# A four-layer kernel: its last feed-forward layer unrolled with int16 rounding, and its weights transposed inside the second attention

**Trace summary.** The page is one execution under the profiler, slowest core; times in us unless marked ns, Lnnn a source line. Parts: engine busy times, 40 slices in busy tenths (PEclk is TensorE's granted clock), DMA queues, the critical chain, the costliest instruction groups (busy, mean ns, idle before and its releaser), DMA issues. The chain is left out here.

```text
span 1070.0 us, 18547 instructions
## 1 busy us (share of the span) xinstructions
PE 740.9 (69%) x4973; PEld 548.8 (51%) x4978; DVE 676.3 (63%) x2415; ACT 466.7 (44%) x1221; POOL 530.6 (50%) x528
## 2 busy tenths in 40 slices
PE   4898898888864724399999997654565466635726
PEld 3565566565543513288888786544543344424213
DVE  3667776777574889655655665244657776672674
ACT  2766666666651210044344343211354544435664
POOL 2445655565563100277777777604867777400004
PEclk9999898889896955599999999977768778886877
DMA  9111011100003710078778879977522333100002
GB/s 250 51 50 51 6 46 49 49 0 2 1 2 118 229 59 20 25 195 238 232 227 240 233 230 182 123 142 224 162 84 84 94 94 90 54 1 0 0 0 79
DMA packets 88007, 107.41 MB, mean 100 GB/s; under 512 B 14416, under 2 KB 77328, under 8 KB 87952
## 3 DMA queue, kind: packets, MB, share of 16 engines
q0 software_dynamic: 15360, 48.25, 19.3%
q1 hardware_dynamic: 72592, 58.50, 17.6%
HBM read 76.84 MB, written 29.88 MB: 100 GB/s over the span
## 5 line engine op out<-in xcount | busy, mean ns | idle before, releaser
L1082 POOL DMA_INDIRECT e_xg<-normed_rows,e_ids x192 | 183.8, 957 | 62.7 <-issue 52.7
L221 POOL TENSOR_TENSOR a_prob<-a_prob,a_rtot 128x1024 f32<-128x1024 f32 x64 | 121.1, 1893 | 133.6 <-DVE a_rtot L554 133.6
L1665 POOL DMA_INDIRECT c_yg<-expert_rows,slot_u x128 | 129.6, 1013 | 37.6 <-issue 37.6
L1193 DVE TENSOR_SCALAR e_y<-e_ps_y,e_weight 128x256 f32<-128x256 f32 x192 | 83.1, 479 | 81.5 <-PE e_ps_y L1157 50.2
L293 ACT ACTIVATE a_prob<-a_prob,a_ntop 128x256 f32<-128x256 f32 x256 | 126.4, 497 | 16.9 <-DVE a_ntop L550 16.9
L1146 PE MATMUL e_ps_h<-e_xgT,e_wsel 128*128 128x128 f32 x768 | 99.8, 285 | 23.8 <-DVE e_wsel L1178 15.8
L1146 PEld LDWEIGHTS e_ps_h<-e_xgT,e_wsel 128*128 128x128 f32 x768 | 92.6, 197 | 39.8 <-issue 22.0
L1113 ACT ACTIVATE e_hT<-e_ps_h 128x256 f32<-128x256 f32 x96 | 36.8, 383 | 141.6 <-PE e_ps_h L1146 141.6
L1108 ACT ACTIVATE e_xgT<-e_ps_x 128x512 f32<-128x512 f32 x96 | 52.3, 595 | 102.2 <-PE e_ps_x L1134 100.4
L546 DVE CUSTOM_DVE_ANT_0 a_prob<-a_ps_s,a_mbias 128x256 f32<-128x256 f32 x256 | 92.8, 418 | 4.4 <-PE a_ps_s L412 2.8
L1157 PE MATMUL e_ps_y<-wdown,e_hT 128*128 x384 | 93.0, 386 | 0.0
(11 more groups left out here) (280 smaller groups left out, 1470.7 us busy)
## 6 DMA issues: line engine op xcount, KB each, us to landing
expert_rows<-e_y SPq DMA_DIRECT2D x48, 512.0 KB
wup<-in_L_ffn_W_up_dram SPq DMA_DIRECT2D x16, 512.0 KB, 5.3
wdown<-in_L_ffn_W_down_dram SPq DMA_DIRECT2D x4, 2048.0 KB, 8.8
e_xg<-normed_rows,e_ids POOLq DMA_INDIRECT x192, 3.8
a_ctxb<-in_ctx_dram SPq DMA_DIRECT2D x8, 256.0 KB
normed_rows<-r_xn SPq DMA_DIRECT2D x8, 256.0 KB, 2.6
c_ctxb<-in_ctx_dram SPq DMA_DIRECT2D x2, 1024.0 KB, 7.2
c_yg<-expert_rows,slot_u POOLq DMA_INDIRECT x128, 2.8
```

The costliest lines, as they stand in the source:

```text
L221: nc.gpsimd.tensor_tensor(prob[:, i % 4], prob[:, i % 4], r, ALU.mult).then_inc(normed, 1)
L1082: nc.gpsimd.indirect_dma_start(xg[:, k, j, :], None, XN, bass.IndirectOffsetOnAxis(ap=ids[:, half, k * U + j:k * U + j + 1], axis=0)).then ...
L1193: ins = nc.vector.tensor_scalar(y[:, k % 2, 2 * p + i, :], ps_y[2 * (k % 2) + p][:, i, :], weight[:, k, 2 * p + i:2 * p + i + 1], None, AL ...
L1665: nc.gpsimd.indirect_dma_start(yg[:, k, t, j, :], None, Y, bass.IndirectOffsetOnAxis(ap=slot_u[:, b * TB + t, j:j + 1], axis=0)).then_inc( ...
```

**Starting point.**

| what | value |
|---|---|
| time, median of 3 runs | 1073.0 us (1071.23 to 1077.7) |
| the profiled execution's own time | 1072.16 us |
| its span in the profile | 1070.0 us |
| mean granted TensorE clock | 0.844 of full speed |
| VectorE busy over the span | 676.3 us (63%) |
| TensorE busy over the span | 740.9 us (69%) |
| ScalarE, GpSimd busy | 466.7 us (44%), 530.6 us (50%) |

**Task.**

```python
def _L1_ffn_ref(x, clip_x, clip_down, w_gate, w_up, w_down):   # x: (8,256,256); w_gate, w_up: (704,256); w_down: (256,704)
    def _act_fake_quant(x, clip_factor):
        scale = sigmoid(clip_factor) * max(abs(x)) / 127        # one number over the whole tensor
        return clip(round(x / scale), -128, 127) * scale
    def _weight_fake_quant(w):
        scale = max(abs(w), axis=1, keepdims=True) / 127        # one number for each row
        return clip(round(w / scale), -128, 127) * scale
    xq = _act_fake_quant(x, clip_x[0])
    gate = einsum('bsh,ih->bsi', xq, _weight_fake_quant(w_gate))
    up = einsum('bsh,ih->bsi', xq, _weight_fake_quant(w_up))
    h = _act_fake_quant(silu(gate) * up, clip_down[0])
    return einsum('bsi,hi->bsh', h, _weight_fake_quant(w_down))
```

**Change tried.**

1. Weights. Their maxima, scales and integers are made by VectorE in batches 1 to 6 of the second attention, one step in each, where before the scales were made in batch 7 and the integers at the end of it. Five of the nine groups of transposes are made in PSUM banks of the second attention behind the last scores and brought out by VectorE; the other four follow the last output projection, and ScalarE brings them out.
2. Rounding. A write to int16 rounds; the clip reads int16 and writes bf16. Nothing is added to x or h. The transposes of x are bf16.
3. x. The first two pairs of token tiles are made ahead of the products, the others between them.
4. h. The scale of up goes into H with the product, so that one number scales all of h. The maxima are taken two blocks at a time between the products, a block or two behind.
5. The down stage runs over 8 steps of 256 tokens instead of 4 of 512. The last additions are shared by GpSimd (steps 0, 2, 4, 6) and VectorE (the others); the last step is stored in two halves.
6. All loops of the layer are unrolled. gate has three buffers instead of two, ps_u three.

```diff
+def weight_step(nc, dve, m, keep, step):
     ...
+    if step in (0, 1):
+        nc.vector.tensor_reduce(keep["wtop"][:, step, :], wgu[:, step], AX.X, ALU.max, apply_absolute_value=True)...
+    if step == 2:
     ...                       # reduce of wd; wscale, dscale, winv, dinv
+    if step in (3, 4):
     ...                       # integers of w_gate or w_up, six operations
+    if step == 5:
     ...                       # integers of w_down, two operations
 def last_layer(nc, a, keep, out):
+        xi = sb("d_xi", [P, 2, 2, D], I16)
+        xb = sb("d_xb", [P, 2, 2, D], BF16)
-        gate = sb("d_gate", [P, 2, N])
+        gate = sb("d_gate", [P, 3, N])
-        hq = sb("d_hq", [P, KI, B * S], BF16)
+        hi = sb("d_hi", [P, 2, KI, M], I16)
+        hq = sb("d_hq", [P, 3, KI, M], BF16)
         @block.scalar
-            with act.Fori(0, NT) as t:
-                for k in range(KI):
     ...
+            nc.scalar.activation(warm[:], sig[:, 0:1], ACT.Silu).then_inc(m["warm_set"], 1)
+            x_T(0)
+            x_T(1)
+            x_int(3)
             act.wait_ge(m["sgu_done"], 1)
+            for i, (t, k) in enumerate(tiles):
+                act.wait_ge(m["gates"], i + 1)
+                if i >= 3:
+                    act.wait_ge(m["h_done"], i - 2)
+                nc.scalar.activation(gate[:, i % 3], ps_g[i % 2][:], ACT.Silu, scale=sgu[:, 0, k:k + 1])...
+                if i % 2 == 1 and i // 2 + 2 < NM:
+                    x_T(i // 2 + 2)
+                if i % 2 == 0 and i // 2 + 4 < NM:
+                    x_int(i // 2 + 4)
+            act.wait_ge(m["rh_done"], 1)
+            nc.scalar.activation(hi[:, 0, 3:KI], H[:, 3:KI, 0:M], ACT.Copy, scale=rh[:, 0:1])...
+            for s in range(1, NM):
+                if s >= 2:
+                    act.wait_ge(m["hq_done"], s - 1)
+                nc.scalar.activation(hi[:, s % 2], H[:, :, s * M:(s + 1) * M], ACT.Copy, scale=rh[:, 0:1])...
         @block.vector
-                    nc.vector.tensor_tensor(H[:, k, bass.ds(t * N, N)], gate[:, k % 2], ps_u[k % 2][:], ALU.mult)...
-                wait_alone(dve, m["h_done"], KI * (t + 1), m["dve_apart"])
-                nc.vector.tensor_reduce(htop[:, :, bass.ds(t, 1)], H[:, :, bass.ds(t * N, N)], AX.X, ALU.max, ...
+            for i, (t, k) in enumerate(tiles):
+                dve.wait_ge(m["ups"], i + 1)
+                dve.wait_ge(m["silu_done"], i + 1)
+                nc.vector.scalar_tensor_tensor(out=hs, in0=ps_u[i % 3][:], scalar=sgu[:, 1, k:k + 1], in1=gate[:, i % 3],
+                                               op0=ALU.mult, op1=ALU.mult).then_inc(m["h_done"], 1)
+                if i % 2 == 0 and i // 2 + 3 < NM:
+                    x_clip(i // 2 + 3)
+                if i % 2 == 0 and i:
+                    pair_top(i // 2 - 1)
+            pair_top(len(tiles) // 2 - 1)
     ...
+            def h_clip(s):
     ...
+                nc.vector.tensor_scalar(hq[:, s % 3], hi[:, s % 2], QMAX, -QMAX - 1.0, ALU.min, ALU.max)...
+            h_clip(0)
+            h_clip(1)
+            for s in range(NM - 1):
+                if s + 2 < NM:
+                    h_clip(s + 2)
+                scale_out(s)
+                if not on_pool(s):
+                    add_out(s)
 def second_attention(nc, a, keep):
         @block.tensor                                  # behind the last scores
+            pe.wait_ge(m["quant"], 2 * KI + C)
+            for g in range(EARLY):                     # EARLY = 5
+                if g == 1:
+                    pe.wait_ge(m["masked"], TB * B - 1)
+                if g == 3:
+                    pe.wait_ge(m["masked"], TB * B)
+                weight_turn(nc, keep, g, w_slots[g]).then_inc(m["w_ready"], 1)
     ...
             project_out(B - 1)
+            for g in range(EARLY, WG):                 # WG = 9
+                pe.wait_ge(m["w_dve"], g - EARLY + 1)
+                weight_turn(nc, keep, g, w_slots[g % EARLY]).then_inc(m["w_ready"], 1)
         @block.vector
+                if 1 <= b <= 6:
+                    weight_step(nc, dve, m, keep, b - 1)
                 combine(b + 1, 0)
     ...
-                if b == B - 1:
-                    weight_scales(nc, dve, m, keep)
     ...
+            for g in range(EARLY - 1):
+                weight_out(g)
             p_T(B - 1, 0)
+            weight_out(EARLY - 1)
             p_T(B - 1, 1)
-            weight_integers(nc, dve, m, keep)
             finish(B - 1)
```

More of the change, by code:

```diff
@@ L12 @@
 I32 = mybir.dt.int32
+I16 = mybir.dt.int16
 U32 = mybir.dt.uint32
@@ new lines, with weight_turn, weight_home @@
+WG = 3 * (KI // 2)
+def weight_turn(nc, keep, g, dst):
+    n, j = g // (KI // 2), g % (KI // 2)
+    for k in range(2):
+        for c in range(C):
+            at = 2 * j + k
+            if n < 2:
+                ins = nc.tensor.transpose(dst[:, c, k * P:(k + 1) * P], keep["wgu"][:, n, at, c * P:(c + 1) * P], keep["ident"][:])
+            else:
+                ins = nc.tensor.transpose(dst[:, k, c * P:(c + 1) * P], keep["wd"][:, c, at * P:(at + 1) * P], keep["ident"][:])
+    return ins
+def weight_home(keep, g):
+    n, j = g // (KI // 2), g % (KI // 2)
+    return keep["wguT"][:, n, :, 2 * P * j:2 * P * (j + 1)] if n < 2 else keep["wdT"][:, 2 * j:2 * j + 2, :]
@@ L1278, in last_layer @@
 def last_layer(nc, a, keep, out):
-    KA = 4
     N = 512
     NT = B * S // N
-    NTILE = N // P
+    M = 2 * P
+    NM = B * S // M
     X, XF, amax, ident = keep["X"], keep["XF"], keep["amax"], keep["ident"]
-    wgu, wd, clips, wscale, dscale = keep["wgu"], keep["wd"], keep["clips"], keep["wscale"], keep["dscale"]
+    wguT, wdT, wscale, dscale, sig = keep["wguT"], keep["wdT"], keep["wscale"], keep["dscale"], keep["sig"]
     with ExitStack() as ctx:
         sb, psum, sem = make_tools(nc, ctx)
-        sig = sb("d_sig", [P, 2])
+        identb = sb("d_identb", [P, P], BF16)
@@ L1315, in last_layer, with on_pool @@
         rh = sb("d_rh", [P, 1])
-        rk = sb("d_rk", [P, KI])
-        orow = sb("d_orow", [P, 2, D])
+        orow = sb("d_orow", [P, D])
         y = sb("d_y", [P, 2, 2, D])
-        ps_t = [psum(f"d_ps_t{i}", [P, 2, 2 * P]) for i in range(2)]
+        ps_t = [psum(f"d_ps_t{i}", [P, C, M], BF16) for i in range(2)]
         ps_g = [psum(f"d_ps_g{i}", [P, N]) for i in range(2)]
[L1322 to L1329, removed]
+        ps_u = [psum(f"d_ps_u{i}", [P, N]) for i in range(3)]
+        ps_m = psum("d_ps_m", [P, 4, P])
+        names = """warm_set ones_set identb_set xi_act spread_done drow_ready drow_done xtop_done xspread_done xall_ready xall_done sx_done rx_done
+            sgu_done xi_done xb_done xqT_ready xqT_done gates ups silu_done h_done
+            top_done ht2_done hspread_done hall_ready hall_done sh_done rh_done orow_done
+            hi_act hi_dve hq_done out_ready y_done x_pool x_dve s_out dve_apart pool_apart act_apart""".split()
         m = {n: sem("d_" + n) for n in names}
         block = ctx.enter_context(nc.Block())
-        WG = 2 * KI // 2 + KI // 2
+        tiles = [(t, k) for t in range(NT) for k in range(KI)]
+        def on_pool(s):
+            return s % 2 == 0 and s < NM - 1
         @block.sync
@@ L1336, in _ @@
             out_t = out.rearrange("b (t p) d -> p (b t) d", p=P)
[L1337 to L1340, removed]
+            for s in range(NM - 1):
+                if on_pool(s):
+                    sp.wait_ge(m["x_pool"], s // 2 + 1)
+                else:
+                    sp.wait_ge(m["x_dve"], s // 2 + 1)
+                sp.dma_start(out_t[:, 2 * s:2 * s + 2, :], X[:, 2 * s:2 * s + 2, :]).then_inc(m["s_out"], 16)
+            for i in range(2):
+                sp.wait_ge(m["x_dve"], NM // 2 + i)
+                at = 2 * (NM - 1) + i
+                sp.dma_start(out_t[:, at:at + 1, :], X[:, at:at + 1, :]).then_inc(m["s_out"], 16)
+            sp.wait_ge(m["s_out"], 16 * (NM + 1))
         @block.gpsimd
@@ L1344, in _ @@
             nc.gpsimd.memset(ones[:], 1.0).then_inc(m["ones_set"], 1)
[L1345 to L1349, removed]
+            nc.gpsimd.tensor_copy(identb[:], ident[:]).then_inc(m["identb_set"], 1)
+            for s in range(NM):
+                if on_pool(s):
+                    pool.wait_ge(m["y_done"], s + 1)
+                    xs = X[:, 2 * s:2 * s + 2, :]
+                    nc.gpsimd.tensor_tensor(xs, xs, y[:, s % 2], ALU.add).then_inc(m["x_pool"], 1)
@@ L1351, in _ @@
         @block.scalar
         def _(act):
[L1353 to L1365, removed]
-                act.wait_ge(m["xqT_ready"], j + 1)
[L1367 to L1374, removed]
@@ L1389, in _ @@
[L1389 to L1401, removed]
@@ L1403, in _, with x_T, x_int @@
[L1403 to L1407, removed]
+            def x_T(j):
+                act.wait_ge(m["xqT_ready"], j + 1)
+                nc.scalar.activation(xqT[:, :, M * j:M * (j + 1)], ps_t[j % 2][:], ACT.Copy).then_inc(m["xqT_done"], 1)
```

(187 more changed lines are left out.)

110 lines of the change are left out of this document (44 added, 66 removed).

**Outcome.** The edit saved 4.0% of the run time.

The changed kernel takes 1033.1 us (median of 4 runs, 1029.3 to 1034.1) where the kernel before took 1075.4 beside it (4 runs, 1071.2 to 1078.2): ratio 0.960, 95% interval 0.956 to 0.965. The profiled execution took 1032.3 us; its span is 1030.6 us, 39.4 less than before.

A forecast was written before the change was run, and what follows sets the result against it. The kernel was taken to be held by hand-offs, not one engine. Savings of 5.3 + 0.7 + 17 + 11 + 2 is 36 us gave 1037, put at 1038 us for additions leaking into batches 1 to 6; range 1030 to 1049.

The forecast's parts named there:

- two largest terms: Last layer: 17 us saved ahead of its first product, 11 from there to the first down product.
- two smaller ones: Last batch of second attention, 5.3 and 0.7 us saved; first down product to the end, 2 us saved.
- 5.3 us leave the path, and about 0.7 more: Second attention's last batch: weight maxima and scales leave VectorE's path, 5.3 us; twelve weight roundings ahead of last residual, 0.7.
- Steps in batches 1 to 6 "nearly all hidden": Second attention, batches 1 to 6: moved weight work, some 1.6 us each, nearly all hidden while GpSimd issues gathers.
- 17 us saved ahead of the first product: Layer's start to first product, 23.1 us: only x scale (2.1) and two pairs of x tiles (about 3.8) remain ahead.
- First product to first down product, 50 us to 39: VectorE paces the 24 tiles, 34 us with bubbles; scale 2.3, first integers and clip 2.9; 11 us saved.
- the sentence that counted the loops' table loads of 1.28 us among the savings: First product to first down product: table loads in the loop, 1.28 us each, counted among the 11 us saved.
- I expect TensorE to start at the low clock and clips and scalings on VectorE to hold it up later: 22, and 4: First down product to the end, 27.8 us: 22 for the down products, 4 for last addition and store; 2 saved.
- The other side, hand-offs one after the other: Each tile waits for ScalarE, VectorE, TensorE in turn: 24 tiles 54 us, serial down stage 56; 1089 us; slower 0.02.

**Why the prediction came out as it did.**

The prediction was 1038 us, 36 us less than before; the kernel takes 1033.1. Side by side the medians fell by 42.3 us, the span of the profile by 39.4. The sum held because its two largest terms held; two smaller ones missed in opposite directions, by 2.3 us too much and 5.6 too little.

The main cause of the gain is that the last layer's products start 5.2 us into the layer instead of 22.7: 17.5 of 39.4 us, predicted as 17. Experiments split it. With the nine groups of weight transposes put back into the layer the first product was 5.7 us later; with all eight pairs of x tiles made ahead of the products, 6.7 us later; and eight pairs by the new operations took 9.9 us from the x scale where the old ones took 13.5 (12.7 with the loops unrolled and nothing else changed). That makes 16.0; the other 1.5 us were not tried alone. Most of them lie ahead of the x scale: it stood 9.2 us into the layer before, and 8.0 with the same nine groups of transposes put back into the changed kernel; why is open. Of this gain, 1.4 us came back as a slower tail of the second attention, and 1.2 as work in the product stage.

The second cause is the rounding and feeding of h behind the last maximum: 15.9 us together. With h rounded in three passes again, and nothing else undone, 7.8 of them were lost: ScalarE needs 2.56 us a step, TensorE 1.8 at the full clock. The remaining 8 belong to what that run kept, the steps of 256 tokens and a first step shared by ScalarE and VectorE; that was read from the timeline (before, six scalings of 3.9 us and a conversion queued behind six more; after, 0.94 us shared by two engines), not tried alone. Some of it is luck: the clock rose 3.4 us after the first down product in this profile, the earliest of all; in one variant that does the same work there it rose after 9.3 us, and the stage took 2.3 us more.

Point by point:

- "5.3 us leave the path, and about 0.7 more" in the last batch of the second attention: missed, 3.7 came. First, the scores were not ready when the maxima of the weights used to start. From the rotation of q to the first mask operation 8.1 us became 3.4, 4.7 saved instead of 5.3. Second, the 0.7 for the weight roundings came: from the start of the output projection to the last residual 2.7 us became 2.0. Third, the transposes put into the wait changed the clock of what followed. From the first transposes of the probabilities to the output projection 7.0 us became 8.6, and 7.3 with the weights' transposes taken out again: the second set of transposes and their product with the values ran in 1.97 and 1.98 us with them, in 1.09 and 1.19 without. The prediction counted the moved transposes as free.
- Steps in batches 1 to 6 "nearly all hidden": right as far as the profiles resolve it. They hold some 10 us of VectorE's work, and from the start of the second attention to the last rotation of q passed 202.6 us in both kernels; five variants of the changed kernel took 200.7 to 202.3.
- 17 us saved ahead of the first product: right, in its parts too. The x scale took 2.0 us (2.1 expected) and two pairs of x tiles 3.2 (3.8 expected).
- First product to first down product, 50 us to 39: 50.4 became 38.8, and VectorE sets the pace: with ten of twelve maxima left out the tiles took 27.2 us instead of 34.8. The tiles saved 3.3 us and the stretch between the last maximum and the first down product 8.3, as the terms of the prediction had it (34 for the tiles, 5.2 behind them; 34.8 and 4.0 came). But the sentence that counted the loops' table loads of 1.28 us among the savings was wrong: they ran beside the 3.35 us maximum. The kernel before with its loops unrolled took 0.999 of its time (0.996 to 1.002).
- "I expect TensorE to start at the low clock and clips and scalings on VectorE to hold it up later: 22, and 4", 2 us saved: the step that missed, 7.6 came. The start at the low clock was right. VectorE held up nothing: its clip of 1,536 values took 0.55 us, and kept in fp32 it took 0.95 with TensorE's stream still unbroken. The stream took 15.3 us, 3.4 of them at the low clock, and 4.8 followed for the last addition and store. Before it took 21.7: three pauses of 1.0, and 11 us at the low clock.
- The other side, hand-offs one after the other (1089 us; its own terms add up to 1087 or 1088): did not come. The engines worked side by side: a pair of tiles took 2.44 us, and 2.65 where a clip of x stood between, where hand-offs in turn would take 4.5.

**What to carry to other kernels.**

Where a stage must end before the next begins, count first what stands ahead of its first product, and move what needs no result of the stage before out of it. Give the moved work a price where it lands: here it left 1.4 us of slower matmuls behind it. Count the passes that each engine makes over a tensor and hold them against TensorE's time for the same step: an int16 write that rounds removes a pass, and pays only where that pass's engine sets the pace (here ScalarE, 2.56 us a step against 1.8). An instruction reloaded in a loop, such as a table load, costs nothing while another engine's longer work covers it; look at what runs beside it before counting it.

**What the runs showed of the hardware.**

- The granted clock rose to 2.4 GHz at very different times after the first down product, although TensorE worked without a pause from that product on: 3.4 us in the changed kernel, 4.2 with all x ahead, 6.3 with h in fp32, 9.3 with the weights transposed in the layer. 96 products took 15.3 to 17.9 us by that alone. Each is one profile. Stretches of the last (stretch, length, busy TensorE, weight loads, VectorE, ScalarE, GpSimd, granted clock, DMA share, GB/s):

```profile
1017.00:1019.00 2.00, 2.00 (x9) 0.86 (x9) 1.32 (x3) 0.86 (x1) 0.00 (x0) 0.50 0.38 131
1019.00:1021.00 2.00, 2.00 (x11) 1.10 (x11) 0.99 (x3) 1.43 (x1) 0.00 (x0) 0.56 0.39 131
1021.00:1023.00 2.00, 2.00 (x16) 1.06 (x14) 1.15 (x3) 1.40 (x2) 1.51 (x1) 1.00 0.00 0
```

- VectorE's conversion of 512 fp32 values to bf16 took 0.43 us, and up to 1.28 us beside GpSimd's addition (three passes of rounding); the clip in place of 1,536 fp32 values 0.95, and up to 1.73. The Trainium skill, "SBUF — State Buffer", "Who interferes with whom", says that VectorE's two-port modes and GpSimd share one pair of ports as an exclusive lock. The trace agrees: each of the three long ones began while a GpSimd addition ran. Where the clip began first it kept its 0.95, and the addition that began during it took 1.93 instead of 1.27.

```profile
1020.14 1.27 POOL L1384 TENSOR_TENSOR X<-X,d_y 128x512 f32<-128x512 f32 x1 [49.06 <-DVE d_y L1577]
...
1020.50 1.73 DVE L1564 TENSOR_SCALAR d_hi<-d_hi 128x1536 f32<-128x1536 f32 x1 [0.43 <-ACT d_hi L1426]
```

- The same untouched stages ahead of the second attention took 733.2 to 743.4 us in eight profiles.
